# Four bias and scale rows: loaded once each and spread over the partitions by products with ones

### What does this kernel compute?

```python
h = tokens(x)                                   # stem, deformable convolution: (32, 36, 192)
y = ln(h) + (attention(ln(h)) @ W_proj + b_proj)
h = h + (y - mu) * rsqrt(var + eps) * gamma + beta
z = ln(h)
hid = gelu(einsum("bth,ehf->betf", z, W1) + b1)
y = einsum("betf,efh->beth", hid, W2) + b2[None, :, None, :]
h = h + einsum("beth,be->bth", y, gate)         # gate: one expert of three, its softmax score
```

### What does the change do?

The three broadcast loads into `gamma`, `beta`, `b_proj` and the one into `b_down` are gone. Four loads of one row each go to partition 32 of the tiles `o` and `y`, which are not used yet, ahead of the first stores of `cells`. TensorE multiplies them by a row of ones into four PSUM banks (`spread_rows`, between the products of batch 7 and the turn of batch 8); VectorE copies three of the results (`norm_rows_copy`, between the combinations of batches 7 and 8), ScalarE the fourth in two parts (`down_rows_copy`, after `rest_copy`). The waits on the loads are changed to suit.

```diff
@@ -210,6 +210,8 @@
         hid = sb("hid", [128, 2, FCH, TOK])
         y = sb("y", [128, 3, C2])
         y_parts = sb("y_parts", [128, C2])
+        norm_rows = o[32:33, :, :, :].rearrange("t a p c -> t (a p c)")[:, 0:3 * C2]
+        down_rows = y[32:33, :, :].rearrange("t a c -> t (a c)")
 
 
         flat = ring[:, :, :, :].rearrange("p s b c -> p (s b c)")
@@ -256,6 +258,7 @@
         dcn_scaled, w_dcn_mm = sem("dcn_scaled"), sem("w_dcn_mm")
         w_dcn_even, w_dcn_odd, bias_evac = sem("w_dcn_even"), sem("w_dcn_odd"), sem("bias_evac")
         ld_up, ld_down = sem("ld_up"), sem("ld_down")
+        ld_rows, rows_mm, down_rows_evac, norm_rows_evac = (sem(n) for n in ("ld_rows", "rows_mm", "down_rows_evac", "norm_rows_evac"))
         ln_chain, xn_ready = sem("ln_chain"), sem("xn_ready")
         t2_mm, t2_evac = sem("t2_mm"), sem("t2_evac")
         qk_mm, q_copied, q_squared = sem("qk_mm"), sem("q_copied"), sem("q_squared")
@@ -477,7 +480,6 @@
                 sp.wait_ge(w_dcn_mm, 6)
                 for e in range(EXPERTS):
                     sp.dma_start(w_down[:, e, :, :], w["W2"][e].rearrange("(f p) n -> p f n", p=128)).then_inc(ld_down, 16)
-                sp.dma_start(b_down[:, :, :], w["b2"].rearrange("e n -> (e n)").partition_broadcast(128)).then_inc(ld_down, 16)
 
             def store_out(g):
                 sp.wait_ge(y_added, 9 * (g + 1))
@@ -503,6 +505,9 @@
             sp.dma_start(dcn_nat, w["dcn_w"].rearrange("(m o) c k l -> o m (c k l)", m=2)).then_inc(ld_dcn, 16)
             load_images(1, 0)
             load_images(1, 1)
+            for i, name in enumerate(("gamma", "beta", "b_proj")):
+                sp.dma_start(norm_rows[:, C2 * i:C2 * (i + 1)], w[name].rearrange("(x n) -> x n", x=1)).then_inc(ld_rows, 16)
+            sp.dma_start(down_rows, w["b2"].rearrange("e n -> (e n)").rearrange("(x n) -> x n", x=1)).then_inc(ld_rows, 16)
 
             sp.wait_ge(zeroed, 3)
             store_edges(0)
@@ -524,8 +529,6 @@
                 sp.dma_start(dst[:, 0, :], src[0:WIDE, :]).then_inc(ld_attn, 16)
                 for i in range(2):
                     sp.dma_start(dst[lower(i), 1, :], src[WIDE:C2, :]).then_inc(ld_attn, 16)
-            for dst, name in ((gamma, "gamma"), (beta, "beta"), (b_proj, "b_proj")):
-                sp.dma_start(dst[:, :], w[name].partition_broadcast(128)).then_inc(ld_attn, 16)
 
             def step(g, has_last, has_next):
                 if g == 0:
@@ -843,6 +846,19 @@
                     up(g, 1, 2)
                 elif k == 8 and g == 0:
                     down(g, 1, 2)
+
+            def spread_rows():
+
+                pe.wait_ge(ld_rows, 16 * 4)
+                pe.wait_ge(ones_ready, 1)
+                pe.wait_ge(bn_evac, bn_done(2, 12))
+                pe.wait_ge(xt_evac, 18)
+                pe.wait_ge(idx_chain, 11 + 1)
+                pe.matmul(ps[6][:, 0:2 * C2], ones, norm_rows[:, 0:2 * C2], start=True, stop=True)
+                pe.matmul(ps[4][:, 0:C2], ones, norm_rows[:, 2 * C2:3 * C2], start=True, stop=True).then_inc(rows_mm, 1)
+                for bank, first, last in ((5, 0, 2), (7, 2, 3)):
+                    mm = pe.matmul(ps[bank][:, 0:C2 * (last - first)], ones, down_rows[:, C2 * first:C2 * last], start=True, stop=True)
+                mm.then_inc(rows_mm, 1)
 
             def turn_unit(n):
 
@@ -938,6 +954,7 @@
                 row_unit(2, 7)
                 dcn_products(0, 6)
                 dcn_products(0, 7)
+                spread_rows()
                 dcn_turn(0, 8)
                 row_unit(2, 8)
                 dcn_products(0, 8)
@@ -1149,7 +1166,7 @@
                 if e == 0 and t == 0 and later(g):
                     pe.wait_ge(y_rest, g)
                 elif e == 0 and t == 0:
-                    pe.wait_ge(ld_down, 16 * 4)
+                    pe.wait_ge(ld_down, 16 * 3)
                 if e == 1:
                     pe.wait_ge(y_added, 9 * g + 3)
                 if e == 2 and t == 1:
@@ -1202,7 +1219,7 @@
                 else:
                     dcn_first()
                 if not has_last:
-                    pe.wait_ge(ld_attn, 16 * 12)
+                    pe.wait_ge(ld_attn, 16 * 9)
                     pe.wait_ge(ld_img, 16)
                     pe.wait_ge(feat_ready, 1)
                 if g == 1:
@@ -1485,9 +1502,16 @@
                 row_copy(2, 7)
                 samp_copy(0, 8)
                 rest_copy()
+                down_rows_copy()
                 row_copy(2, 9)
                 row_copy(2, 10)
                 row_copy(2, 11)
+
+            def down_rows_copy():
+
+                act.wait_ge(rows_mm, 2)
+                act.activation(b_down[:, 0:2, :], ps[5][:, 0:2 * C2].rearrange("p (e c) -> p e c", e=2), ACT.Copy).then_inc(down_rows_evac, 1)
+                act.activation(b_down[:, 2, :], ps[7][:, 0:C2], ACT.Copy).then_inc(down_rows_evac, 1)
 
             def copy_banks(g, s, dst, done):
 
@@ -1960,6 +1984,13 @@
                     ins = dve.tensor_copy(unit, own[:, :].unsqueeze(2).to_broadcast([TT, 3, HEADS]))
                 ins.then_inc(feat_ready, 1)
 
+            def norm_rows_copy():
+
+                dve.wait_ge(rows_mm, 1)
+                for i, dst in enumerate((gamma, beta)):
+                    dve.tensor_copy(dst[:, :], ps[6][:, C2 * i:C2 * (i + 1)])
+                dve.tensor_copy(b_proj[:, :], ps[4][:, 0:C2]).then_inc(norm_rows_evac, 1)
+
             def combine_first():
 
                 part_copy(0)
@@ -1997,6 +2028,7 @@
                 combine(0, 6, 7)
                 leaky(2, 1, 1, 2)
                 combine(0, 7, 8)
+                norm_rows_copy()
                 combine(0, 8, 9)
                 leaky(2, 1, 2, 3)
                 row_copy(2, 8)
@@ -2025,9 +2057,9 @@
                     dcn_tokens(g, range(FULL, FULL + 1))
                 else:
                     combine_first()
+                norm_in(g)
                 if not has_last:
-                    dve.wait_ge(ld_attn, 16 * 12)
-                norm_in(g)
+                    dve.wait_ge(norm_rows_evac, 1)
                 if g >= 2:
                     add_experts(g - 1, 3, 5)
                 if g < 2:
@@ -2049,7 +2081,7 @@
                 if has_next:
                     combine(g + 1, 1, 2)
                 if not has_last:
-                    dve.wait_ge(ld_down, 16 * 4)
+                    dve.wait_ge(down_rows_evac, 2)
 
             steps(step)
             gate_logits(GROUPS - 1)
```

### Where does the old version spend its time?

One profiled execution on the slowest core, in us unless ns is written; L12 is line 12 of the kernel. 1 busy time (PEld: TensorE's weight loads), 2 busy tenths in 40 slices (PEclk: granted clock), 3 DMA queues, 4 the chain that ended last, 5 costly groups with the idle time before them and its releaser, 6 DMA issues.

```text
span 433.4 us, 8131 instructions
## 1 busy us (share of the span) xinstructions
PE 372.2 (86%) x2808; PEld 270.6 (62%) x2808; DVE 294.3 (68%) x1120; ACT 218.3 (50%) x522; POOL 172.4 (40%) x168
## 2 busy tenths in 40 slices
PE   7997495994998789999989699798988978899997
PEld 3475253663785347776856477577557747766675
DVE  3845584964676987993769989656798975566222
ACT  2475563763266775534654655263547525442610
POOL 3125888782047784500466654027764300000000
PEclk9669578696999669999999999999999999999999
DMA  6779779989985533409655334005544200000000
GB/s 132 151 179 236 215 206 276 304 248 266 218 261 155 153 100 100 123 7 229 170 138 146 105 99 122 2 20 146 147 109 113 74 2 2 0 2 20 2 1 22
DMA packets 58720, 54.17 MB, mean 125 GB/s; under 512 B 42554, under 2 KB 51031, under 8 KB 58679
## 3 DMA queue, kind: packets, MB, share of 16 engines
q1 hardware_dynamic: 48824, 25.27, 23.2%
q0 software_dynamic: 9216, 28.32, 23.1%
q10 hardware_dynamic: 639, 0.05, 0.1%
HBM read 38.51 MB, written 15.11 MB: 124 GB/s over the span
## 4 chain that ended last, share of the span: by engine, by line
PE 50%; DVE 15%; ACT 12%; DMA 7%; issue 5%; POOL 4%; SPq 2%; DVEq 0%; ACTq 0%; POOLq 0%
PE bank L1159 9%; PE bank L1129 6%; PE bank L1136 5%; DMA ring<-cells,cell 4%; PE bank L806 4%; PE bank L1071 4%; POOL ring L615 4%; DVE acc L1711 3%; DVE bank L1711 2%; DVE o L1804 2%; ACT hid L1556 2%; PE bank L1035 2%; PE bank L680 2%; PE bank L718 2%; ACT bank L1329 2%
## 5 line engine op out<-in xcount | busy, mean ns | idle before, releaser
L615 POOL DMA_INDIRECT ring<-cells,cell x144 | 159.4, 1107 | 145.4 <-DVE mv L1771 71.3
L1556 ACT ACTIVATE hid<-bank,b_up 128x288 f32<-128x288 f32 x72 | 32.0, 497 | 60.7 <-PE bank L1136 60.6
L1711 DVE SCALAR_TENSOR_TENSOR acc<-ring,corner,acc 128x96 f32<-128x96 f32 x180 | 42.6, 306 | 20.5 <-ACT acc L1329 20.5
L1129 PE MATMUL bank<-xfT,w_up 128*128 128x288 f32 x144 | 45.1, 435 | 8.7 <-ACT hid L1556 5.3
L1159 PE MATMUL bank<-w_down,hid 128*128 128x192 f32 x288 | 52.1, 332 | 0.0
L1159 PEld LDWEIGHTS bank<-w_down,hid 128*128 128x128 f32 x288 | 46.2, 190 | 4.6 <-issue 4.4
L806 PE MATMUL bank<-w_dcn,shared 128*128 128x192 f32 x192 | 40.6, 350 | 8.5 <-ACT shared L1338 8.5
L1711 DVE SCALAR_TENSOR_TENSOR bank<-ring,corner,bank 128x96 f32<-128x96 f32 x168 | 39.6, 310 | 4.6 <-ACT bank L1329 4.2
L806 PEld LDWEIGHTS bank<-w_dcn,shared 128*128 128x128 f32 x192 | 32.4, 198 | 15.4 <-ACT shared L1338 11.5
L680 PE MATMUL bank<-xt,w_stem 48*96 48x384 f32 x96 | 30.4, 660 | 11.6 <-ACT h L1317 6.2
L1129 PEld LDWEIGHTS bank<-xfT,w_up 128*128 128x128 f32 x144 | 25.7, 197 | 18.2 <-ACT hid L1556 7.7
(11 more groups left out here) (207 smaller groups left out, 642.1 us busy)
## 6 DMA issues: line engine op xcount, KB each, us to landing
cells<-ring SPq DMA_DIRECT2D x12, 288.0 KB, 5.2
cells<-h SPq DMA_DIRECT2D x12, 288.0 KB, 4.8
cells<-ring SPq DMA_DIRECT2D x4, 864.0 KB, 9.1
xs<-in_x_dram SPq DMA_DIRECT2D x28, 108.0 KB
ring<-cells,cell POOLq DMA_INDIRECT x144, 3.1
cells<-w_up SPq DMA_DIRECT2D x6, 288.0 KB
cells<-w_down SPq DMA_DIRECT2D x6, 288.0 KB, 5.8
w_down<-in_L_ffn_W_dram SPq DMA_DIRECT2D x3, 576.0 KB
```

Source lines behind the costliest of these rows:

```text
L615: pool.indirect_dma_start(ring[:, ring_slot(k), j, :], None, cells[g][0:HALF_CELLS, :] if k < EARLY else cells[g], bass.IndirectOffsetOnAx ...
L1129: pe.matmul(up_bank(g, n)[:, 0:TOK], w_up[:, e, 128 * f:128 * f + 128], xfT[:, 0, :], start=True, stop=False)
L1556: act.activation(hid[:, e % 2, f, :], up_bank(g, n)[:, 0:TOK], ACT.Gelu, bias=b_up[:, n:n + 1]).then_inc(gelu_done, 1)
L1711: ins = dve.scalar_tensor_tensor(acc[:, k % 3, :, j, :] if c == 3 else part_sum, ring[:, ring_slot(k), j, C1 * c:C1 * (c + 1)].rearrange(" ...
```

### What were the times without the change?

| what | value |
|---|---|
| time, median of 3 runs | 437.62 us (436.27 to 438.55) |
| the profiled execution's own time | 435.25 us |
| its span in the trace | 433.4 us |
| busy: TensorE, VectorE, ScalarE, GpSimd | 372.2, 294.3, 218.3, 172.4 us |
| mean granted TensorE clock | 0.929 of full speed |
| chain that ended last: TensorE, VectorE, ScalarE, DMA | 50%, 15%, 12%, 7% of the span |

### What happened to the run time?

The kernel now needs 2.0% more time.

| what | before | after |
|---|---|---|
| time, median of 10 runs each | 436.02 us (432.49 to 440.83) | 443.85 us (442.35 to 448.07) |
| ratio, with its 95% interval | 1 | 1.0202 (1.0151 to 1.0253) |
| the profiled execution's own time; its span | 435.25; 433.4 us | 444.41; 442.6 us |

The change makes the kernel slower: by 2.0% in the ratio, by 7.8 us between the medians. The profiled executions differ by 9.2 us, and that difference can be followed step by step.

What follows compares the result with a forecast made beforehand. No engine was taken to have spare work in the last step of the first group's sampling. 6.2 + 0.4 + 1.7 - 1.1 is 7.2 us, cut to 6.5 for later waits: 444.1 us, range 440.5 to 447.

Steps and rivals of the forecast that it cites:

- The order: Last step of the first group's sampling: combination after VectorE's new copies begins at 109.0, not 102.6 us; turn 6.2 us later.
- ScalarE's copies: ScalarE's two copies of the other row, before the remaining row copies: about 0.4 us added.
- a full clock at the turn: Last batch some 3 us earlier, TensorE at full clock regains the rest: about 439 us; chance within 0.5% 0.07.
- Row loads ahead of the stores: Four row loads queue before the first stores of cells, which gate the first gather: up to 1.7 us added.
- the removed broadcasts: Stretch of 60 to 80 us, DMA engines full: three transfers, 288 KB, gone, saving 1.1 us; the fourth on no path.

### Why was the prediction right, and where it was not?

The forecast was 6.5 us slower; it is 7.8 us by the medians, 2.02% (1.51 to 2.53) by the ratio. The main cause is the order of the engines' instructions round the last batch of the first group: VectorE copies the spread rows before it combines the batch, the copies wait for the products with ones, and those stand behind TensorE's products of the batch before. In the profiled executions this moves TensorE's turn of the batch from 4.24 to 10.15 us behind the start of its scaling, and the attention behind it takes the delay to the end (319.03 and 319.04 us from its start). With all four broadcast transfers put back and the order alone kept, the kernel was still 1.15% slower (0.51 to 1.80). With products and copies moved off this stretch the turn followed the scaling of the batch after 4.10 us, but the whole kernel was still 1.47% slower (0.27 to 2.67), with a batch that came later: the cause is shown for the stage, and how much of the whole loss it makes only roughly.

That the number came so near is partly luck: one cost of 1.80 us, TensorE's clock behind the turn, was missing from the sum, two smaller terms in it, 0.4 us and a net 0.6 us, did not show, and the 444.1 us were counted from a first median of 437.62 us, where the comparison gave 436.02 us.

- **The order, forecast at 6.2 us: right.** It measured 5.91 us. The terms were those of the rows: 2.3 us for the first two products at half clock (forecast 2.1), 0.8 us for three copies (1.0), and a combination of 2.83 us that before ran beside TensorE's products. With the copies alone moved behind the combination only 1.6 us came back, since TensorE's turn then still waited for the products.
- **ScalarE's copies, forecast at 0.4 us: this step failed.** They run from 116.96 to 117.67 us, while TensorE is busy. In the kernel with products 128 rows deep in place of the narrow ones, with TensorE at full clock, it was idle for 0.08 us right behind them (113.5 to 114.2 us).
- **TensorE's clock behind the turn, not in the sum: 1.80 us.** The stretch from the turn to the attention took 10.52 instead of 8.72 us. TensorE ran at 1.2 GHz from the turn to about 119 us, where before the change it had been at 2.4 GHz since shortly behind 107 us. The forecast named a full clock at the turn as a way in which the loss might vanish; the clock went the other way. With products of the same columns but 128 rows deep, of other operands, it rose at about 110 us, and this stretch took 8.43 us. Where the products with ones stayed ahead of the turn, that stretch was the longer the more of it lay at half clock: 9.84 us with the order alone (3.6 us at half clock), 9.87 with the row loads late (4.5), 10.52 with the change (5.9), and 10.86 with VectorE's copies moved behind the combination (9.7). The Trainium skill, in TensorE: Matmul & The Clock Gate, section "The HAM clock gate", says that "the default state is throttled, and activity releases the throttle". The runs agree in that a busy TensorE came back to 2.4 GHz 3.7 us after it resumed in the kernel before, and after 5.9 us with deep products. They differ in that with the products one row deep and VectorE's copies behind the combination, it was busy from 104.4 us on and the granted clock stayed at 0.50 to about 120.5 us, 9.7 us of that behind the last of them. So the narrow products go with the late rise; why it came that late is not shown.
- **Row loads ahead of the stores, forecast at up to 1.7 us, less 1.1 us for the removed broadcasts: not shown.** The first store was indeed issued 1.9 us later (27.02 against 25.14 us) and the first gather began 2.2 us later. But that does not decide when the last batch lands. In the four kernels with the row loads ahead of the stores the first gather began at 36.65 to 38.99 us and the last batch was scaled from 101.89 to 105.01 us; in the four without, at 35.27 to 36.07 us and from 100.47 to 103.52 us. The two lines below are the first gathers of two kernels. The one with deep products, row loads ahead of the stores, began to gather at 38.99 us and scaled its last batch from 101.89 us; the one with the order alone, row loads late, began at 36.07 us and scaled it from 103.52 us.

```profile
38.99 1.11 POOL L618 DMA_INDIRECT ring<-cells,cell  x1 [10.57 <-DMA cells<-ring]
```

```profile
36.07 1.73 POOL L621 DMA_INDIRECT ring<-cells,cell  x1 [7.82 <-DVE corner L1723]
```

- **The landing itself.** Over eight profiled executions the last batch was scaled from 100.47 to 105.01 us. The 1.48 us by which the change was later than the kernel before lie within that spread, and no run ties them to the change or to the 1.1 us of transfers that it saves. With row loads late and the order of the change the kernel took 1.0164 times the time before without the broadcasts (1.0071 to 1.0258), and 1.0115 times with them (1.0051 to 1.0180): no gain from their removal is to be seen.
- **What stays open.** With order and row loads both moved the kernel was still 1.03% slower (0.17 to 1.89). The products with ones, 2.2 us on a busy TensorE, make part of that; whether the rest is a later landing that the change brings, or its scatter, was not settled.

### What carries over to other kernels?

A product or copy that is cheap by itself costs what waits behind it: before new instructions go into engines that run in a fixed order, look at which engine waits last in that stretch, and place them where it waits for something else, behind the hand-over and not ahead of it. Moving a transfer of 288 KB off busy DMA engines to TensorE and VectorE saved nothing that could be measured here, while 20.7 instead of 13.0 us passed between the scaling of a batch and the attention that needs it. Where TensorE has just paused, look at the granted clock of what follows as well.

### What did the runs show of the hardware?

With products one row deep in the stretch, TensorE stayed at half its clock for longer. Where it resumed at half clock without them, the granted clock was at 1.0 after 3.7 us in the kernel before (103.56 to about 107.3 us), 5.9 us with added products 128 rows deep, and 7.4 us with products and copies moved off (98.73 to about 106.2 us), the longest such case round this batch. With added products of the same 1152 columns but one row deep it took 11.8 us with the order alone and 13.9 us in the change, both with a pause of 1.81 us in between, and 16.1 us with VectorE's copies behind the combination, with TensorE busy throughout (104.45 to about 120.5 us). Of these, 5.4 to 9.7 us lie behind the last narrow product, so these products alone are not shown to be the whole reason. At full clock the narrow products did not bring the clock down by themselves (1.00 from 103.8 to 106.0 us with the row loads late); in the pause of 2.75 us behind them it fell to 0.50.
